# Image 1: delta's sum made chunk by chunk within the scan, with the logarithms in the tokens' place

**Profiler page.** One profiled execution on the slowest core, in us unless ns is written; L12 is line 12 of the kernel. 1 busy time (PEld: TensorE's weight loads), 2 busy tenths in 40 slices (PEclk: granted clock), 3 DMA queues, 4 the chain that ended last, 5 costly groups with the idle time before them and its releaser, 6 DMA issues.

```text
span 1048.4 us, 7844 instructions
## 1 busy us (share of the span) xinstructions
PE 748.0 (71%) x2237; PEld 366.5 (35%) x2237; DVE 794.5 (76%) x1081; ACT 331.9 (32%) x456; POOL 605.9 (58%) x560
## 2 busy tenths in 40 slices
PE   3346958587877787577888878683868686858684
PEld 1123313132322134344454444243633333324332
DVE  4889742899999588789999999859566666666572
ACT  1020155854453165112112211010623525252520
POOL 0000000277753078777777777777777777777774
PEclk9666988799999696668687777765678787869786
DMA  4000017000000721111111111373414332423321
GB/s 118 0 0 1 0 30 164 3 0 1 0 1 0 152 68 43 45 52 50 50 53 50 52 51 50 88 186 90 126 51 133 83 113 84 113 80 106 88 81 50
DMA packets 29648, 65.59 MB, mean 63 GB/s; under 512 B 12240, under 2 KB 12496, under 8 KB 28496
## 3 DMA queue, kind: packets, MB, share of 16 engines
q0 software_dynamic: 16384, 33.59, 12.0%
q1 hardware_dynamic: 12368, 28.98, 10.6%
q10 hardware_dynamic: 864, 2.64, 1.2%
HBM read 50.75 MB, written 5.77 MB: 54 GB/s over the span
## 4 chain that ended last, share of the span: by engine, by line
POOL 45%; issue 16%; DVE 12%; PE 6%; DMA 4%; ACT 1%; POOLq 0%; ACTq 0%; DVEq 0%
POOL got L777 45%; DVE scratch L1171 6%; DVE scratch L1178 3%; DMA got<-corner_table,idx_slot 2%; DVE prodg L835 1%; PE PS L1054 1%; PE PS L911 1%; DMA G<-XN 1%; PE PS L912 1%; PE PS L1271 1%; DMA got<-corner_table,idx_all 1%; PE PS L920 1%; PE PS L1047 1%; PE PS L1039 1%; PE PS L930 0%
## 5 line engine op out<-in xcount | busy, mean ns | idle before, releaser
L777 POOL DMA_INDIRECT got<-corner_table,idx_slot x432 | 427.2, 989 | 131.6 <-issue 128.9
L1039 PE MATMUL PS<-parts,selb 96*128 96x512 bf16 (+1 forms) x256 | 89.9, 453 | 81.6 <-DVE scratch L1097 41.8
L1054 PE MATMUL PS<-scratch,wt 128*128 128x512 f32 x256 | 146.9, 705 | 0.5 <-DVE scratch L1178 0.5
L1469 PE MATMUL PS<-scratch,UZ 128*128 128x512 f32 x180 | 100.7, 718 | 34.2 <-DVE scratch L1454 34.2
L777 POOL DMA_INDIRECT got<-corner_table,idx_all x80 | 86.3, 1079 | 62.1 <-DVE prime L1345 38.0
L812 PE MATMUL PS<-ln_g,w 128*128 128x32 f32 x576 | 99.3, 339 | 0.0
L812 PEld LDWEIGHTS PS<-ln_g,w 128*128 128x128 f32 x576 | 96.8, 262 | 0.0
L1547 POOL MEMSET w<- 128x1152 f32 x1 | 1.1, 1058 | 158.8 <-POOLq L598 158.8
L818 ACT ACTIVATE G<-PS 128x32 f32 (+1 forms) x32 | 6.2, 196 | 246.2 <-PE PS L812 246.2
L1469 PE MATMUL PS<-XN,UZ 128*128 128x512 f32 (+1 forms) x108 | 62.1, 735 | 24.2 <-DVE XN L1454 24.2
L1054 PEld LDWEIGHTS PS<-scratch,wt 128*128 128x128 f32 x256 | 58.6, 229 | 57.3 <-issue 47.4
(11 more groups left out here) (347 smaller groups left out, 1354.1 us busy)
## 6 DMA issues: line engine op xcount, KB each, us to landing
UZ<-dense_rows SPq DMA_DIRECT2D x16, 512.0 KB
got<-corner_table,idx_slot POOLq DMA_INDIRECT x432, 2.5
UZ<-dense_rows SPq DMA_DIRECT2D x64, 64.0 KB
XN<-ln_g SPq DMA_DIRECT2D x6, 256.0 KB, 5.0
got<-corner_table,idx_all POOLq DMA_INDIRECT x80, 2.5
corner_table<-scratch SPq DMA_DIRECT2D x1, 1056.0 KB, 10.2
corner_table<-XN SPq DMA_DIRECT2D x1, 1056.0 KB, 10.4
X<-in_x SPq DMA_DIRECT2D x4, 256.0 KB, 5.2
```

The source lines that it names most:

```text
L777: pool.indirect_dma_start(got[:, slot, tap, :, :].rearrange("p k c -> p (k c)"), None, tables[b], bass.IndirectOffsetOnAxis(ap=index[:, ta ...
L1039: last = nc.tensor.matmul(PS[:, first + n, :], selb[:, which, j, :], parts[:, bass.ds(i * CHUNK + n * BANK, BANK)], start=True, stop=True)
L1054: last = nc.tensor.matmul(PS[:, 4 + n, :], wt[:, W_SUM:W_SUM + P], dBC[:, j % 2, n * BANK:(n + 1) * BANK], start=False, stop=(j == PAIRS - 1))
L1469: last = nc.tensor.matmul(PS[:, n % 4, :], steps[rows, j, :, :].rearrange("p b c -> p (b c)"), ramps[k][rows, j, :], start=(j == 0), stop= ...
```

**Timings so far.**

- time, median of 3 (lowest, highest): 1052.72 us (1050.01, 1053.54)
- the profiled execution's own time, its span: 1050.21 us, 1048.4 us
- mean granted TensorE clock: 0.786
- busy: VectorE, TensorE, GpSimd, ScalarE: 794.5, 748.0, 605.9, 331.9 us
- gathers on GpSimd (L777): number, busy: 512, 513.5 us
- chain that ended last, largest shares: GpSimd 45%, issue 16%, VectorE 12%
- the four sums of image 1 (L895): from 415.5 us, 1.206 us each

**Reference program.**

```python
def _mamba(xn, ...):                       # layer 3
    ...
    u = silu(conv1d(xin))
    dt, Bm, Cm = split(u @ W_xproj.T)
    delta = softplus(dt @ W_dt.T + b_dt)   # the change acts on this
    def step(h, xs):
        d_t, B_t, C_t, u_t = xs
        h = exp(d_t[..., None] * A) * h + (d_t * u_t)[..., None] * B_t[:, None, :]
        return h, einsum('bdn,bn->bd', h, C_t)
    ...
    y = (ys + u * D) * silu(z)
    return y @ W_out.T

def _L3_conv_ref(data_im, weight, offset_w, mask_w):   # layer 4
    offset, mask = conv(data_im, offset_w), sigmoid(conv(data_im, mask_w))
    col = bilinear samples of data_im at 9 shifted places per pixel, times mask
    return einsum('op,bphw->bohw', weight, col)
```

**Patch.** The sum of the two parts of delta for image 1 moves from the end of the projection to the head of each chunk of the scan, where VectorE makes it just before `du`, and ScalarE waits for it chunk by chunk. The logarithms of image 1 are written over that image's tokens (`XN[:, 1, :]`), which are not read any more by then. Several semaphores of the dense part are merged; the order and the waits there stay in effect the same, but for TensorE's first dense product, which waits for both tables where it waited for one.

```diff
-        log_tmps = [got_flat[:, 0:L], chunk_buffer(4, 4)]
+        log_tmps = [got_flat[:, 0:L], XN[:, 1, :]]
...
             else:
                 left(3), low(2), low(3)
-                for c in range(NCHUNK):
-                    project_delta(v, 1, c)
             between(3)
...
         def scan_scalar(act, i, c, between=nothing):
+            act.wait_ge(pr["delta_ready"], c + 1)
             for j in range(PAIRS):
...
         def scan_vector(v, i, c, between=nothing):
             tok = bass.ds(i * CHUNK, CHUNK)
+            v.wait_ge(pr["v_ready"], c + 1)
+            v.wait_ge(pr["log_done"], c + 1)
+            tell(v, nc.vector.tensor_tensor(dl[:, tok], dl[:, tok], log_tmps[1][:, tok], ALU.add), pr["delta_ready"], c + 1)
             vchain(v, nc.vector.tensor_tensor(du, dl[:, tok], u[:, tok], ALU.mult))
...
-            sp.dma_start(rows_dram.rearrange("q k n -> (q k) n"), fields_t).then_inc(de["rows_in"], 16)
+            sp.dma_start(rows_dram.rearrange("q k n -> (q k) n"), fields_t).then_inc(de["tables_in"], 16)
...
-            nc.scalar.activation(hats[k], loads[k][:, 0, :], ACT.Abs, bias=negy[:, 0:1]).then_inc(de["absd"], 1)
+            nc.scalar.activation(hats[k], loads[k][:, 0, :], ACT.Abs, bias=negy[:, 0:1]).then_inc(de["ramps"], 1)
...
-                act.wait_ge(pr["delta_ready"], 8)
                 with nc.scalar.Fori(0, NCHUNK) as i:
...
-                v.wait_ge(pr["delta_ready"], 8)
                 v.wait_ge(pr["parts_ready"], 8)
                 with nc.vector.Fori(0, NCHUNK) as i:
```

More of the change, by code:

```diff
@@ L738, in build @@
         knot = sb("knot", [P, SLOPES])
-        de = {n: sem("dense_" + n) for n in ("iota", "rows_out", "rows_in", "steps_out", "steps_in", "table_done", "absd", "ramps",
+        de = {n: sem("dense_" + n) for n in ("rows_out", "tables_in", "steps_out", "table_done", "ramps",
                                              "prods", "t_psum", "t_used", "sum_psum", "added")}
@@ L1412, in dense_first @@
             sp.wait_ge(de["rows_out"], 1)
-            sp.dma_start(rows_dram.rearrange("q k n -> (q k) n"), fields_t).then_inc(de["rows_in"], 16)
+            sp.dma_start(rows_dram.rearrange("q k n -> (q k) n"), fields_t).then_inc(de["tables_in"], 16)
             sp.wait_ge(de["table_done"], 1)
             sp.dma_start(steps[0:64, 0:8, :, :].rearrange("p j b c -> p (j b c)"),
-                         steps_odd[64:P, :, :, :].rearrange("p j b c -> p (j b c)")).then_inc(de["steps_in"], 16)
-            sp.wait_ge(de["rows_in"], 16)
-            sp.wait_ge(de["steps_in"], 16)
+                         steps_odd[64:P, :, :, :].rearrange("p j b c -> p (j b c)")).then_inc(de["tables_in"], 16)
+            sp.wait_ge(de["tables_in"], 32)
         def dense_load(sp, n):
@@ L1423, in dense_load @@
             if n >= RING:
-                sp.wait_ge(de["ramps"], (SLOPES + 1) * (n - RING + 1))
+                sp.wait_ge(de["ramps"], (SLOPES + 2) * (n - RING + 1))
                 sp.wait_ge(de["t_used"], n - RING + 1)
@@ L1433, in dense_scalar @@
             if n == 0:
-                act.wait_ge(de["iota"], 4)
+                act.wait_ge(l3["w3_zero"], 5)
                 act.wait_ge(de["table_done"], 1)
@@ L1439, in dense_scalar @@
                 act.wait_ge(de["t_psum"], n - RING + 1)
-            nc.scalar.activation(hats[k], loads[k][:, 0, :], ACT.Abs, bias=negy[:, 0:1]).then_inc(de["absd"], 1)
+            nc.scalar.activation(hats[k], loads[k][:, 0, :], ACT.Abs, bias=negy[:, 0:1]).then_inc(de["ramps"], 1)
             nc.scalar.activation(ramps[k][:, 0, :], loads[k][:, 1, :], ACT.Relu, bias=knot[:, 0:1]).then_inc(de["ramps"], 1)
-            act.wait_ge(de["absd"], n + 1)
+            act.wait_ge(de["ramps"], (SLOPES + 2) * n + 1)
             nc.scalar.activation(hats[k], hats[k], ACT.Relu, bias=1.0, scale=-1.0).then_inc(de["ramps"], 1)
@@ L1452, in dense_weights @@
                 rows = up if j == SLOPES - 1 else slice(0, P)
-                v.wait_ge(de["ramps"], (SLOPES + 1) * n + 2 + j)
+                v.wait_ge(de["ramps"], (SLOPES + 2) * n + 3 + j)
                 nc.vector.scalar_tensor_tensor(ramps[k][rows, j, :], ramps[k][rows, j, :], 1.0, hats[k][rows, :],
@@ L1460, in dense_sample @@
             if n == 0:
-                pe.wait_ge(de["steps_in"], 16)
+                pe.wait_ge(de["tables_in"], 32)
                 pe.wait_ge(l3["below_in"], 4 * B)
@@ L1550, in _ @@
                     nc.gpsimd.iota(negy[rows, :], [[0, 1]], base=0, channel_multiplier=-1,
-                                   allow_small_or_imprecise_dtypes=True).then_inc(de["iota"], 1)
-                    pool.wait_ge(de["iota"], 2 * s + 1)
+                                   allow_small_or_imprecise_dtypes=True).then_inc(l3["w3_zero"], 1)
+                    pool.wait_ge(l3["w3_zero"], 2 * s + 2)
                     nc.gpsimd.iota(knot[rows, :], [[-2, SLOPES]], base=1 - s, channel_multiplier=0,
-                                   allow_small_or_imprecise_dtypes=True).then_inc(de["iota"], 1)
-                    pool.wait_ge(de["iota"], 2 * s + 2)
+                                   allow_small_or_imprecise_dtypes=True).then_inc(l3["w3_zero"], 1)
+                    pool.wait_ge(l3["w3_zero"], 2 * s + 3)
                 for c in range(NCHUNK):
```

**Estimate beforehand.** The prediction took GpSimd's gathers to bound the kernel from about 400 us on; -6.0 us of stall, +0.5 us weighing product and +1.6 us new stall gave -3.9 us, so 1048.8 us, range 1045.5 to 1052.2 us.

**After the run.** The kernel needs nearly the same time, 0.41% less.

The kernel after took 1045.23 us (median of 6 runs, 1044.93 to 1048.46) against 1050.98 us for the kernel before (median of 6, 1049.65 to 1053.54). The ratio of after to before is 0.9959, 95% interval 0.9942 to 0.9976, so 0.41% or 4.3 us less. It is worked out from all runs and not from the two medians, which are 5.75 us apart; the text goes by the ratio. In a later job, on one chip with other kernels, the ratio was 0.9959 again (0.9946 to 0.9972).

A forecast was written before the change was run, and what follows sets the result against it.

The forecast's parts named there:

- GpSimd's gathers are the path, VectorE's time is not: From about 400 us to the end, GpSimd's gathers bound the kernel; only 3.4 us were spent waiting for VectorE's products.
- A gather stands still while the VectorE operation that it meets runs, and goes on at its end: In the deformable convolution, a 0.94 us gather took 6.98 us beside the four sums and weighing product, 1.71 us beside du.
- The stall that goes: At the row of four sums behind the projection: 6.0 us of stall go, less some 0.5 us for the weighing product.
- The stall that comes: One sum ahead of du in each of four scan chunks adds stall, say 0.4 us a chunk, 1.6 us in all.
- The sum: Net change of the kernel's time from stalls removed and added: -6.0 + 0.5 + 1.6 = -3.9 us.
- The way to slower: In each scan chunk VectorE falls behind, sum and du hold a gather 2 us; about 1055.5 us; slower by over 0.3%: 0.07.

**Why the prediction was right.**

The change gained 0.41% (ratio 0.9959, 0.9942 to 0.9976) because a row of four VectorE sums, each with both operands in SBUF and with no wait between them, no longer stands in the way of GpSimd's gathers. In the kernel before, one gather that takes 0.94 us undisturbed took 6.98 us beside that row and the weighing product behind it. With the four sums alone put back in a row the kernel took as long as before (ratio 0.9997), and the stretch from the first gather's start to the last one's end had its old length, 669.2 us (665.4 us in the kernel after); with a wait behind each sum of that row, and nothing else changed in the kernel before, the kernel gained the same 0.4% (ratio 0.9963). So the cause is settled: it is the row without gaps, not the place of the sums, of the logarithms, or the merged semaphores.

The forecast was 3.9 us less than 1052.72 us, that is 1048.8 us (1045.5 to 1052.2). By its ratio the kernel after gains 4.3 us, and counted from 1052.72 us it stands at 1048.4 us. The kernel before itself came out lower with more runs (median 1050.98 us), and the median after, 1045.23 us, lies 0.3 us below the stated range: the size of the gain was foreseen, the absolute time only as far as the start was right.

Point by point:

- *GpSimd's gathers are the path, VectorE's time is not.* Right. The gathers were busy for 3.8 us less and their stretch was 3.84 us shorter. Extra VectorE work of 5.0 us ahead of the scan, reading PSUM and with waits, left the ratio at 0.9965. Leaving out or doubling the four sums in the scan (4.9 us of VectorE) moved the gathers by 1.3 and 1.9 us only (ratios 0.9954 and 0.9984).
- *A gather stands still while the VectorE operation that it meets runs, and goes on at its end.* Right for operations with two SBUF operands; the prediction did not say that it hangs on the operands. Beside four extra operations of the same length that read one operand from PSUM, three gathers took 0.94 to 1.03 us each; beside the same row from SBUF two took 1.97 and 3.30 us, the second with the weighing product's 1.3 us in it. The times of the two kernels don't tell them apart (ratios 0.9991 and 0.9997), because behind the PSUM row the weighing product held a fourth gather, for 3.06 us. The clearer case is the weighing product itself: with its weights in PSUM it held none of image 0's gathers, where it had held 31 for 12.7 us, and the kernel took 0.9939 of the time before.
- *The stall that goes: 6.0 us, less 0.5 us for the weighing product.* 6.04 us went, and in the profile after the weighing product there cost nothing: the gather begun beside it at 418.12 took 0.94 us. The operation ahead of it cost 0.16 us. So 5.9 us, not 5.5 us.
- *The stall that comes: 0.4 us a chunk, 1.6 us in all.* Right. The sums of the four chunks held gathers of 1.90, 1.20, 1.98 and 1.21 us, and du four of 1.06, 1.04, 1.05 and 1.04 us: 2.96 us over 0.94 us each. Before, du alone held three of 1.71, 1.21 and 1.21 us: 1.31 us. The difference is 1.65 us.
- *The sum: -3.9 us.* -5.9 and +1.65 are -4.25 us. The stretch of gathers shrank by 3.84 us; the other 0.4 us came back in scattered changes of which gather meets which operation, which I did not foresee (the other weighing products of image 0 held gathers for 12.7 us where it had been 12.0 us). The ratio says 4.3 us. That -3.9 us hits the 3.84 us so closely is in part luck: the 0.4 us by which the stall that goes was put too low and the 0.4 us that came back cancel.
- *The way to slower*, a sum and du that hold a gather together (2.5 us more in all, which is 1055.2 us and not 1055.5), did not come: the wait between them lets it through. The gather begun 0.15 us into the first sum ended 0.82 us after that sum, 1.4 us ahead of where it would have ended had du held it too.

The timeline of the profile after shows how regular it is. In the second, third and last chunk of the scan the gather that met the sum (L1091) ended 0.81 to 0.83 us after the sum did:

```profile
484.98 1.21 DVE L1091 TENSOR_TENSOR XN<-XN  x1
485.81 1.20 POOL L777 DMA_INDIRECT got<-corner_table,idx_slot  x1 [0.31 <-issue]
...
546.70 1.22 DVE L1091 TENSOR_TENSOR XN<-XN  x1
546.75 1.98 POOL L777 DMA_INDIRECT got<-corner_table,idx_slot  x1 [0.30 <-issue]
...
605.05 1.21 DVE L1091 TENSOR_TENSOR XN<-XN  x1
605.88 1.21 POOL L777 DMA_INDIRECT got<-corner_table,idx_slot  x1 [0.30 <-issue]
```

What stays open is when a boundary without a wait lets a gather through: none did in the row of real sums (a gather of 6.98 us both times), two boundaries did with a row of extra operations that wrote to another tile (gathers of 1.07 and 1.97 us). That the real row held as one is measured; why it did is not.

**What to carry to other kernels.**

Where a stream of GpSimd gathers is the path, look at the gathers that take longer than the rest, and at what VectorE ran until 0.8 us before their end; don't count VectorE's load. Put a wait for the semaphore of the operation just issued between VectorE operations with two SBUF operands instead of letting them run in a row (here one line gave 0.4%), or take one operand from PSUM (the weighing product so held no gather). Don't cut such an operation in pieces when others stand right behind it: with the weighing product in two halves the kernel came out 0.3% slower than the kernel before, where it had been 0.4% faster.

**What the runs showed of the hardware that I had not expected.**

- A held gather ends 0.81 to 0.83 us after the end of the VectorE operation that holds it, or of the last one of a row, in each of the holds read above, whatever the operation's length (0.76 to 1.37 us).
- Where a gather's record begins against VectorE's does not decide by itself whether it is held. The gather of 6.98 us did not begin ahead of VectorE's work: the last operation of the projection (L1009, both operands from SBUF) was still running, and the sums followed it without a gap:

```profile
414.33 1.21 DVE L1009 TENSOR_TENSOR parts<-scratch,parts 32x1024 bf16<-32x1024 f32 x1 [1.44 <-ACT parts L963]
```

  A gather begun 0.14 us ahead of a weighing product (399.58 against 399.72, after) was held until 0.82 us after its end, where VectorE had run without a gap; one begun 0.02 us ahead (418.12 against 418.14) took 0.94 us, where VectorE had waited. The Trainium skill's page "SBUF — State Buffer", section "Who interferes with whom", has it of VectorE's 2-port modes that whoever issues first gets the shared ports for the whole instruction; by the starts in these records the second of the two gathers fits that and the first does not, but these operations are two-operand ones and no run shows that they use such a mode.
- Behind a row that read PSUM and had no waits, a gather begun 0.9 us ahead of the weighing product was held for 2.12 us, until 0.82 us after the product's end; with a wait behind each operation of the row that hold was gone. It does not happen each time: the same pair of operations, the first reading PSUM and the second with two SBUF operands and no gap between, left a gather begun 0.14 us ahead of the second at 0.94 us in the kernel before (403.64) and held one with the same lead for 1.2 us in the kernel with the product in halves (405.50).
- A gap of 0.04 us between two VectorE operations in the records (415.94 to 415.98, with a wait between) was enough for a held gather to go on.
